# Self-attention: the rotated halves added on VectorE instead of GpSimd, and the rebuilding operations placed elsewhere between the evacuations

### What does this kernel compute?

```python
def attn(hs):                                  # 16 heads of 128, T = 256 tokens per core
    q, k = rope(hs @ Wq.T), rope(hs @ Wk.T)    # x1*cos - x2*sin , x2*cos + x1*sin
    v, g = hs @ Wv.T, hs @ Wg.T
    s = clip(hs @ Ws1.T @ Ws2.T + bs2, -32, 32)
    es, enz = exp(s), exp(-cumlogsumexp(s))
    A = mask(q @ k.T * DK ** -0.5)
    qv = softmax(enz * (A @ es))
    o = mask((qv * enz) @ es.T) @ v
    return (rmsnorm(o) * gnorm * silu(g)).reshape(T, H * DV) @ Wo.T

def nf4_roundtrip(w):                          # for each of the three feed-forward weights
    s = blockwise_absmax(w, 64)
    idx = argmin(abs(w / s - NF4))             # 16 levels
    return NF4[idx] * requantised(s)
```

### Which lines change?

`rope_add` moves from GpSimd's list to VectorE's: there its four operations of a unit stand behind the rotations that they need. The counts of `rebuild` calls between the other operations change; a unit now has 32 of them instead of 33 (unit 1, which has no `add_out`, 28 instead of 30), the first unit 22 instead of 23, so that 17 instead of 12 are left for the last call. `unit` has four ahead of `rotate(n, 0)` that were not there, one instead of four ahead of `a_evac(n, 2)`, and six instead of eight at its end.

```diff
--- before.py
+++ after.py
@@ -529,14 +529,6 @@
                     pool.wait_ge(var_eps, t + 1)
                     G.tensor_tensor(rstd[:, t:t + 1], vare[:, t:t + 1], half_neg[:, 0:1], ALU.pow).then_inc(rstd_done, 1)
 
-            def rope_add(n, j):
-
-                dst = (qr, kr)[j]
-                pool.wait_ge(roped_m, 4 * n + 2 * j + 2)
-                after(pool, a_ready, 4 * n)
-                G.tensor_tensor(dst[:, 0, :], rm[:, 0, 0], rm[:, 1, 1], ALU.subtract).then_inc(roped, 1)
-                G.tensor_tensor(dst[:, 1, :], rm[:, 1, 0], rm[:, 0, 1], ALU.add).then_inc(roped, 1)
-
             def below_max(m):
                 pool.wait_ge(ok_max, m + 1)
                 after(pool, prob_enz, m)
@@ -569,8 +561,6 @@
                 if m >= 0:
                     below_max(m)
                     scaled(m)
-                rope_add(n, 0)
-                rope_add(n, 1)
                 if m >= 0:
                     roots(m)
 
@@ -638,6 +628,14 @@
                 table = rope[:].rearrange("p s (b t) -> p s b t", b=1).to_broadcast([P, 2, 2, T])
                 V.tensor_tensor(rm[:, j % 2].rearrange("p s (b t) -> p s b t", b=2), half, table, ALU.mult).then_inc(roped_m, 1)
 
+            def rope_add(n, j):
+
+                dst = (qr, kr)[j]
+                dve.wait_ge(roped_m, 4 * n + 2 * j + 2)
+                after(dve, a_ready, 4 * n)
+                V.tensor_tensor(dst[:, 0, :], rm[:, 0, 0], rm[:, 1, 1], ALU.subtract).then_inc(roped, 1)
+                V.tensor_tensor(dst[:, 1, :], rm[:, 1, 0], rm[:, 0, 1], ALU.add).then_inc(roped, 1)
+
             def inverse_sums(n):
                 dve.wait_ge(cum_ready, n + 1)
                 after(dve, prob_enz, n - 1)
@@ -765,39 +763,46 @@
                 rotate(0, 0)
                 rebuild(3)
                 rotate(0, 1)
-                rebuild(3)
+                rebuild(2)
+                rope_add(0, 0)
+                rebuild(1)
                 rotate(0, 2)
                 rebuild(2)
                 rotate(0, 3)
-                rebuild(7)
+                rebuild(1)
+                rope_add(0, 1)
+                rebuild(6)
                 a_evac(0, 0)
                 a_evac(0, 1)
                 inverse_sums(0)
-                rebuild(2)
                 a_evac(0, 2)
                 a_evac(0, 3)
-                rebuild(3)
+                rebuild(4)
 
             def unit(n):
                 m, l = n - 1, n - 2
                 clip(n)
+                rebuild(4)
                 rotate(n, 0)
-                rebuild(5)
+                rebuild(6)
                 if l >= 0:
                     add_out(l, 0)
-                    rebuild(3)
+                    rebuild(4)
                     add_out(l, 1)
                 ok_chain(m)
+                rebuild(2)
                 rotate(n, 1)
                 ok_sum(m)
                 ok_eps(m)
+                rope_add(n, 0)
+                rebuild(3)
+                rotate(n, 2)
                 rebuild(4)
-                rotate(n, 2)
-                rebuild(5)
                 rotate(n, 3)
                 w2_evac(m, 0)
                 w2_evac(m, 1)
-                rebuild(4)
+                rope_add(n, 1)
+                rebuild(2)
                 w2_evac(m, 2)
                 w2_evac(m, 3)
                 inverse_sums(n)
@@ -805,10 +810,10 @@
                 a_evac(n, 0)
                 a_evac(n, 1)
                 gated(m)
-                rebuild(4)
+                rebuild(1)
                 a_evac(n, 2)
                 a_evac(n, 3)
-                rebuild(8)
+                rebuild(6)
 
             variances()
             normalised()
```

### Where does the old version spend its time?

One profiled execution on the slowest core, in us unless ns is written; L12 is line 12 of the kernel. 1 busy time (PEld: TensorE's weight loads), 2 busy tenths in 40 slices (PEclk: granted clock), 3 DMA queues, 4 the chain that ended last, 5 costly groups with the idle time before them and its releaser, 6 DMA issues. The chain is left out here.

```text
span 479.1 us, 6538 instructions; the slowest of 8 cores (470.5 to 479.1 us)
## 1 busy us (share of the span) xinstructions
PE 392.8 (82%) x1904; PEld 239.3 (50%) x1904; DVE 368.2 (77%) x517; ACT 140.9 (29%) x219; POOL 67.1 (14%) x74
## 2 busy tenths in 40 slices
PE   0878986399889998898898646999999969858985
PEld 0323465377655865486547413433333313428974
DVE  2278689959997898879899877878797863768841
ACT  0210120011211121111213124527657646813650
POOL 1002005005300421042114320000001000100430
PEclk9997999789979999999997786599999979986988
DMA  7579694731204200120426444720000000000001
GB/s 198 196 232 275 210 339 155 215 118 68 111 0 149 89 1 1 60 88 1 123 67 87 47 103 143 181 114 0 24 2 23 2 22 1 23 1 1 2 0 44
DMA packets 14404, 42.14 MB, mean 88 GB/s; under 512 B 4968, under 2 KB 5680, under 8 KB 11684
## 3 DMA queue, kind: packets, MB, share of 16 engines
q1 hardware_dynamic: 13940, 41.38, 28.8%
q10 hardware_dynamic: 432, 0.36, 0.3%
HBM read 34.95 MB, written 2.55 MB: 78 GB/s over the span
## 5 line engine op out<-in xcount | busy, mean ns | idle before, releaser
L1717 PE MATMUL x_ps<-x_passed,x_step_ident 128*128 128x512 bf16 (+1 forms) x198 | 60.7, 380 | 7.5 <-DVE x_passed L1520 6.0
L923 PE MATMUL a_pj<-a_xT,ae_chunks 128*128 128x256 f32 x256 | 64.5, 412 | 2.0 <-DMA ae_chunks<-in_wqk 2.0
L923 PEld LDWEIGHTS a_pj<-a_xT,ae_chunks 128*128 128x128 f32 x256 | 52.3, 209 | 10.6 <-issue 2.6
L1585 DVE TENSOR_REDUCE x_mx<-x_pm 128x2 f32<-128x1024 f32 x28 | 34.3, 1224 | 10.8 <-PE x_pm L1670 10.6
L1520 DVE TENSOR_SCALAR x_passed<-w_raw 128x1408 bf16<-128x1408 bf16 x66 | 30.9, 519 | 14.9 <-PE x_ps L1717 14.8
L1717 PEld LDWEIGHTS x_ps<-x_passed,x_step_ident 128*128 128x128 bf16 x198 | 18.4, 99 | 42.2 <-issue 31.4
L877 PE MATMUL a_pj<-ae_chunks,a_xT 128*128 128x512 f32 x64 | 33.6, 682 | 6.3 <-DMA ae_chunks<-in_wg 4.5
L1437 ACT ACTIVATE x_E<-x_pd 128x1024 f32<-128x1024 f32 x28 | 28.5, 1018 | 25.0 <-PE x_pd L1690 24.8
L1447 ACT ACTIVATE x_signs<-w_raw,x_middles 128x1408 bf16<-128x1408 bf16 x24 | 34.4, 1460 | 1.8 <-DVE w_raw L138 0.9
L166 DVE TENSOR_TENSOR a_pos<-a_pos,a_lev 128x1408 bf16<-128x1408 bf16 x30 | 29.5, 985 | 0.0
L877 PE MATMUL a_pj<-ae_wv,a_xT 128*128 128x512 f32 x64 | 29.2, 602 | 0.0
(11 more groups left out here) (215 smaller groups left out, 697.3 us busy)
## 6 DMA issues: line engine op xcount, KB each, us to landing
ae_chunks<-in_wqk SPq DMA_DIRECT2D x8, 1024.0 KB, 10.8
ae_chunks<-in_wg SPq DMA_DIRECT2D x4, 1024.0 KB, 9.8
ae_wv<-in_wv SPq DMA_DIRECT2D x4, 1024.0 KB, 9.6
a_wo<-in_wo SPq DMA_DIRECT2D x4, 1024.0 KB, 6.9
a_lev<-in_w SPq DMA_DIRECT2D x3, 704.0 KB, 6.2
a_aw<-in_w SPq DMA_DIRECT2D x3, 704.0 KB, 6.2
a_wt<-in_w SPq DMA_DIRECT2D x5, 352.0 KB, 3.3
weights_scratch<-a_wt SPq DMA_DIRECT2D x5, 352.0 KB, 2.3
```

The source lines that it names most:

```text
L923: last = mm(pj[:, j % 2, b * T:(b + 1) * T], w[:, c, j * P:(j + 1) * P], xT[:, c, :], start=c == 0, stop=c == C - 1)
L1585: V.reduce_max(mx[:, u % 2, at:at + 9:8], score_banks(u, p)[:], AX_X).then_inc(pm_done, 1)
L1717: step = mm(level_sum[:, c0:c1], step_ident[:, j], ring[:, n % (SIGN_SLOTS if signed else STEP_SLOTS), c0:c1], start=j == 0, stop=j == STE ...
```

### How long did it take before?

| | before |
|---|---|
| time, median of 3 runs | 481.69 us (480.33 to 482.87) |
| the profiled execution's own time | 480.67 us |
| span of the slowest core in the profile | 479.1 us (the cores: 470.5 to 479.1) |
| TensorE (PE) busy | 392.8 us, 82% |
| VectorE (DVE) busy | 368.2 us, 77% |
| ScalarE (ACT) busy | 140.9 us, 29% |
| GpSimd (POOL) busy | 67.1 us, 14% |
| granted TensorE clock, mean of the slowest core | 0.908 of full speed |

### What was predicted before the run?

The prediction took TensorE to set the pace in the self-attention units, idle when VectorE is late. Gains of 15 us and a few more, less 4 and perhaps 2 us, left about 12 us: 469.5 us, range 461 to 477.

### Did it help?

The edit saved 3.5% of the run time.

The changed kernel takes 464.25 us (median of 4 runs, 462.39 to 466.91) against 481.02 us; the ratio is 0.965 with a 95% interval of 0.959 to 0.971. That is 16.8 us less. Three executions further down in which the cores of one die ran at a lower clock (503.21 us with the additions alone, 501.23 us with the seam's places alone, 511.76 us of the kernel before) are left out of the times and ratios.

What follows compares the result with a forecast made beforehand.

Steps and rivals of the forecast that it cites:

- TensorE sets the pace, and its idle time is VectorE coming late: Self-attention units: TensorE idles while VectorE reaches evacuations late behind rebuilding operations; 5.62 and 2.16 us at seams, 1.14 inside.
- a middle unit close on its TensorE time: Middle unit, 49 us long with TensorE busy for 44 us: can shrink to that busy time as VectorE's load falls.
- A gap also costs clock, and a few us more come back where it doesn't fall: Behind the second seam: sixteen matmuls took 6.61 us, 3.62 at full clock; a few us more gained at seams.
- The masks come earlier, about 4 us in the first unit and about 2 us in the others: Last two evacuations of a unit: three rebuilding operations fewer ahead, two of 1.6 us in the first unit.
- the clip's two further operations: The clip that the next scores wait for comes some two operations earlier still than the masks; no separate time given.
- VectorE's load falls by about 5 us, since the additions cost 10 us and end stretches of 15 us: VectorE over eight pairs: sixteen additions at about 0.6 us, against operations no longer stretched from 0.88 to 1.95 us.
- The sum: 15 us in the units and a few for the clock, 4 us for five more operations in the tail, 2 us for new waits, about 12 us: All units and the tail: gains of 15 us and a few more, less 4 and 2 us, leave about 12 us.
- 4 us for five more operations in the tail: Behind the last gating, where TensorE was seen waiting: five more rebuilding operations cost 4 us.
- 2 us for new waits: Loss allowed for waits that the change newly creates: perhaps 2 us.
- The last unit: Last self-attention unit: 2 us to gain within the 15 us put for all units.

Runs made afterwards that it cites:

- the seam's places alone: Kernel before, additions on GpSimd: five rebuilding operations around a unit's last two masks moved ahead of its first rotation, two in the first unit moved behind its masks; 470.40 us.

### Why was the prediction right, and where a step missed?

The main cause of the 16.8 us is where VectorE's rebuilding operations stand in its list, not which engine adds the rotated halves. With the new places and the additions left on GpSimd the kernel took 467.1 us, against 479.9 us before, which is 12.8 us; with the additions on VectorE and the old places it took 474.3 us, which is 5.7 us. Together they took 464.3 us. The two overlap, and on top of the places the additions bring 3 to 4 us. (A seam, below, is where TensorE goes from one unit to the next: it starts the next unit's small projection, `project_s`, when the last masked scores of the unit are there. The units are counted from 0. The tail is the stretch behind the last unit.)

- **TensorE sets the pace, and its idle time is VectorE coming late.** Right for the kernel before. The four units got 16.35 us shorter (medians over eight cores); 10.0 us of it was TensorE's idle time, and 6.4 us was busy time of the same matmuls. In the changed kernel it holds less well: VectorE is idle for only 2.0 us of unit 1 and 2.4 us of unit 2 (7.0 and 5.9 us before), and unit 1 kept its 39.36 us when a later clip made TensorE wait up to 3.17 us for it there. The prediction had a middle unit close on its TensorE time; units 1 and 2 kept 2.2 and 2.8 us above it.
- **A gap also costs clock, and a few us more come back where it doesn't fall.** The clock did fall behind gaps, but a few us on top of the waits is a term that the runs do not bear out at the later seams. On the core first looked at, at the second seam before, TensorE had stood idle for 2.16 us, the granted clock of the next 6.6 us was 0.55 of full speed, so mostly the lower of its two levels, 1.2 GHz, and sixteen matmuls took 6.61 us. After the change it had stood idle for 0.42 us, the granted clock was 1.00, and they took 3.69 us.

```profile
139.00:145.60 6.60, 6.60 (x20) 5.02 (x16) 6.18 (x8) 0.00 (x0) 0.00 (x0) 0.55 0.14 55
```

```profile
129.20:133.00 3.80, 3.75 (x20) 2.96 (x16) 3.49 (x6) 0.10 (x1) 0.00 (x0) 1.00 0.02 4
```

  (Windows view behind the second seam, before and after: stretch, length, busy PE, PEld, DVE, ACT, POOL, granted clock, DMA share, GB/s.)

  But the slow matmuls only filled a wait. On three other cores of the kernel before they took 3.7 us behind the same gap, and TensorE then waited 4.01 us for the clip instead of 0.81 us; on all eight cores the scores against es start 8.16 us behind the seam, and 7.60 us behind the third one. Those three cores were not faster but slower in unit 2 (51.4 to 52.1 us against 49.9 us), since on them the clock fell behind the longer wait, in work that no wait follows: sixteen matmuls of the output projection took 8.34 us on core 7 and 7.1 us at full clock. Only at the first seam, where TensorE went on without a wait, did the fallen clock delay it directly: the scores started 5.7 to 6.8 us behind the seam, by the clock of the core, and unit 1 was 42.0 to 43.0 us long. So the 6.4 us of busy time are not 6.4 us of the gain, and how many of them are was not measured apart.

- **The masks come earlier, about 4 us in the first unit and about 2 us in the others.** Right for the first unit, if a little large: the two operations of 1.6 us that left the way of its last masks are on the path, and the new places alone gave 3.05 us there. Wrong for the others, and this is the step that missed. The prediction counted the three operations ahead of the last two masks as the main gain of the seam, about 2 us, and the clip's two further operations as an extra. With those three operations put back ahead of the masks and taken out behind them, so that the clip kept its place, the kernel took 465.2 us, the same as the changed one. With the masks left early and the clip behind four more operations it took 469.9 us, 5.6 us more. TensorE needs the masks to start the next unit's small projection, but the scores against es, 4 us of TensorE's work further on, need the clip, and the clip comes last. So what counts is the number of rebuilding operations between the gating and the clip: 12 before, 7 after, 7 in the kernel that lost nothing, 11 in the one that lost 5.6 us. The time from the transposes of the outputs to those scores follows it: at the second seam 11.4 us with 12 of them (with the additions on either engine), 10.9 us with 11, and 6.9 to 8.2 us with 7, over seven kernels.
- **VectorE's load falls by about 5 us, since the additions cost 10 us and end stretches of 15 us.** Right in size. An addition took 0.68 us, sixteen of them 10.9 us, and VectorE's busy time fell by 5.8 us with the additions moved alone (368.2 to 362.4 us), so the stretches were about 16.7 us; in the trace of the kernel before, fifteen rebuilding operations beside an addition are longer by 14.3 us together. The Trainium skill, "SBUF — State Buffer", section "Who interferes with whom", says that a VectorE instruction with two SBUF inputs contends with a GpSimd instruction that reads SBUF. The same section of the Trainium skill says that a VectorE instruction in a two-port mode contends with GpSimd too, and that there the one that issues second waits for the whole instruction of the first. The trace agrees that the two engines hold each other up: a maximum of two bf16 tiles took 1.95 us instead of 0.88, and a comparison 1.58 instead of 0.52, beside additions on GpSimd, which took 1.99 and 1.91 us there and 1.27 us at their shortest.

```profile
111.05 1.99 POOL L537 TENSOR_TENSOR a_qr<-a_rm 128x512 f32<-128x512 f32 x1
113.01 1.91 POOL L538 TENSOR_TENSOR a_qr<-a_rm 128x512 f32<-128x512 f32 x1
113.71 1.58 DVE L147 TENSOR_SCALAR a_lev<-a_wt 128x1408 bf16<-128x1408 bf16 x1
```

  But little of that load was on the path. The additions were worth 1.7 us in the first unit, where TensorE waited 4.0 us for GpSimd's last addition and 1.8 us for VectorE's, and about half a us in each middle unit with the new places; 5.7 us alone, 3 to 4 us on top of the places.
- **The sum: 15 us in the units and a few for the clock, 4 us for five more operations in the tail, 2 us for new waits, about 12 us.** The range of 461 to 477 us held, but the measured gain is 16.8 us. The units gave 4.8, 3.3, 4.1 and 4.1 us, where 4, 4 to 5, 4 to 5 and 2 were put. The last unit was mis-sized by half. Its two waits of 0.74 us for the masks of the second weights and one of 1.53 us for its last masks, which the sum did not name, went, while its wait for the clip grew from 1.76 to 2.94 us. The tail took 3.07 us, the same in the kernels that carry 17 operations there (12.1 to 12.9 us for the stretch) against those that carry 12 (9.8 us). The 2 us of new waits were not to be found as a loss: TensorE waited for the clip before too, and the wait got longer because the matmuls ahead of it run at full clock; where they did so before, it was 4.01 us at the second seam, against 2.20 us after. The rest of the program, at which the sum put nothing, gave 1.4 us in the mean over the cores. So the 469.5 us came from terms of which two, the masks at the later seams and the clock, were not separate gains, and the good fit of the sum for the units (15 us and a few, 16.35 measured) is in part luck.

What stays open: unit 1 gave 2.9 us with all the places and 0.2 us with those of the seam alone, where TensorE waited 4.3 us between 55 and 225 us for the masks of the second weights ahead of the outputs, against 1.5 us before. That it is the fewer operations ahead of those masks that help there is read from the waits; it was not tried alone. The other reading is that VectorE's list for that unit was simply full: it was idle for 2.5 us of the unit there, against 7.0 us before.

### What carries over to other kernels?

When an independent load is spread through an in-order list, count the filler operations between each producer's last gate and each result that the pacing engine needs, and put them behind the result that comes last on that chain; moving them only between two results of the same chain moves the wait and saves nothing. Taking an operation away from a slower engine that slows a faster one lowers the faster one's busy time, but it saves time only where that engine is waited for. And slow matmuls behind a gap on TensorE are not a price by themselves: look at what TensorE waits for next, on several cores. Here 3 us of slow matmuls behind a gap of 2.2 us delayed nothing, since the next wait ended at the same time on the cores that ran at full clock.

### What was not expected of the hardware?

- TensorE's busy time is not a constant of the program: it fell by 6.4 us in the four units with the same instructions.
- The same gap costs the clock on some cores and not on others. In the kernel before, behind 2.16 us of idle, sixteen matmuls took 6.6 us on four cores, 5.07 us on one and 3.7 us on three; with the additions alone, behind 2.15 us, 5.41 us on all eight; with three operations back ahead of the masks, behind 1.70 us, 5.41 us on two and 3.7 us, the length at full clock, on six.
- A GpSimd addition lengthens the VectorE operation beside it by one of two amounts. Of fifteen rebuilding operations in the kernel before, twelve took 1.07 us more (0.88 to 1.95 us for a maximum, 0.51 to 1.58 us for a comparison) and three 0.49 us more.
